# Rank loop of a graph network's edge sort: transposes wait for the high one-hots alone, low one-hots laid out value by column

**Profiler page.** One profiled execution on the slowest core, in us unless ns is written; L12 is line 12 of the kernel. 1 busy time (PEld: TensorE's weight loads), 2 busy tenths in 40 slices (PEclk: granted clock), 3 DMA queues, 4 the chain that ended last, 5 costly groups with the idle time before them and its releaser, 6 DMA issues.

```text
span 2697.3 us, 37130 instructions
## 1 busy us (share of the span) xinstructions
PE 1945.2 (72%) x10325; PEld 1579.0 (59%) x10325; DVE 1721.5 (64%) x6026; ACT 1107.3 (41%) x2943; POOL 1736.1 (64%) x1772
## 2 busy tenths in 40 slices
PE   6888888842476667752987878777776777777775
PEld 2555555532344444431875777777774777777775
DVE  8777777763589986668984454444546454444544
ACT  6444444420155555541114444444444444444441
POOL 3677777776777777750002777777772777777772
PEclk8555555555588777775997777777777777777775
DMA  2000000013222222330003444444452444444432
GB/s 88 4 5 5 5 5 5 5 29 98 76 79 77 77 78 76 81 43 0 2 2 107 130 127 131 128 131 129 127 122 81 131 126 131 127 130 131 126 118 33
DMA packets 114108, 209.39 MB, mean 78 GB/s; under 512 B 46138, under 2 KB 57212, under 8 KB 113532
## 3 DMA queue, kind: packets, MB, share of 16 engines
q0 software_dynamic: 69632, 146.42, 19.9%
q1 hardware_dynamic: 44284, 60.61, 7.3%
HBM read 193.30 MB, written 13.60 MB: 77 GB/s over the span
## 4 chain that ended last, share of the span: by engine, by line
POOL 46%; PE 19%; issue 17%; DVE 15%; DMA 3%; ACT 1%; DVEq 0%; POOLq 0%; SPq 0%
POOL arena L1350 19%; POOL kv L1350 12%; POOL kv L956 12%; PE PS L1217 5%; PE PS L631 5%; PE PS L608 2%; DVE arena L456 2%; POOL sorted_d L691 2%; DVE arena L541 2%; DVE arena L535 2%; DMA kv<-kv_d,S 1%; PE PS L628 1%; DVE arena L451 1%; PE PS L581 1%; PE PS L1453 1%
## 5 line engine op out<-in xcount | busy, mean ns | idle before, releaser
L1350 POOL DMA_INDIRECT arena<-kv_d,S x528 | 514.7, 975 | 160.9 <-issue 160.6
L1350 POOL DMA_INDIRECT kv<-kv_d,S x352 | 343.1, 975 | 326.9 <-DMA kv_d<-arena 220.2
L1453 PE MATMUL PS<-work,R 128*128 128x128 f32 x1760 | 507.2, 384 | 34.1 <-DVE work L1385 33.8
L1444 PE MATMUL PS<-arena,work 128*128 x1760 | 358.1, 367 | 236.8 <-DVE work L1369 224.5
L691 POOL DMA_INDIRECT sorted_d<-S,rows x416 | 416.0, 1000 | 170.6 <-issue 146.0
L956 POOL DMA_INDIRECT kv<-kv_d,S x440 | 429.2, 975 | 146.6 <-issue 127.1
L1444 PEld LDWEIGHTS PS<-arena,work 128*128 128x128 f32 x1760 | 308.0, 263 | 251.2 <-issue 251.0
L1453 PEld LDWEIGHTS PS<-work,R 128*128 128x128 f32 x1760 | 360.8, 254 | 53.6 <-issue 53.2
L1455 PEld LDWEIGHTS PS<-wts,R 128*128 128x128 f32 x1760 | 355.3, 250 | 0.0
L787 PE MATMUL PS<-kv,work 128*128 128x440 f16 x832 | 230.3, 437 | 140.8 <-DVE work L765 139.4
L1426 ACT ACTIVATE wts<-red 128x16 f32<-128x16 f32 x220 | 47.5, 216 | 639.7 <-DVE red L1377 639.7
(11 more groups left out here) (280 smaller groups left out, 3060.1 us busy)
## 6 DMA issues: line engine op xcount, KB each, us to landing
work<-segT_d SPq DMA_DIRECT2D x165, 256.0 KB, 3.3
kv<-kv_d,S POOLq DMA_INDIRECT x792, 2.6
arena<-kv_d,S POOLq DMA_INDIRECT x528, 2.8
sorted_d<-S,rows POOLq DMA_INDIRECT x416, 2.1
kv_d<-arena SPq DMA_DIRECT2D x12, 512.0 KB, 2.9
sorted_d<-S SPq DMA_DIRECT2D x1, 2200.0 KB, 7.8
S<-sorted_d SPq DMA_DIRECT2D x1, 2040.0 KB, 8.6
work<-in_edge_attr_dram SPq DMA_DIRECT2D x1, 1660.0 KB
```

The source lines that it names most:

```text
L1350: gp.indirect_dma_start(out=ring[s][:, j, :], out_offset=None, in_=kv1_d[l], in_offset=bass.IndirectOffsetOnAxis(ap=S1[:, t, 1:2], axis=0) ...
L1444: done = nc.tensor.matmul(banks[7][:, j * DM:(j + 1) * DM], RT[:, g % 2, j * P:(j + 1) * P], table[:, ds(blocks[g % 3][j] * (3 * DM), DM)] ...
L1453: nc.tensor.matmul(PS[:, ds(blocks[g % 3][j] * DM, DM)], R[:, s, j, :], vw[:, n % 3, j, :], start=False, stop=True, skip_group_check=True)
```

**Starting point.**

| | before |
|---|---|
| median time (lowest to highest of 3 runs) | 2701.12 us (2696.52 to 2707.3) |
| the profiled execution: its time, its span | 2699.1 us, 2697.3 us |
| busy share of the span: PE, PEld, DVE, ACT, POOL | 72%, 59%, 64%, 41%, 64% |
| 200 to 300 us (in the rank loop), busy of 100 us: PE, DVE, ACT, POOL | 88.59, 78.77, 46.31, 74.49 us |
| granted TensorE clock from 80 to 550 us | 0.50 (1.2 of 2.4 GHz) |
| 600 to 620 us, busy of 20 us: PE, DVE, ACT, POOL | 0, 0, 0, 15.14 us |

**Computes.**

```python
def reference(x, src, dst, edge_attr_8, ...):
    def _L0_gnn_ref(edge_features, e2e, attn_bias, Wq, ...):
        src_e, dst_e = (e2e[0], e2e[1])
        ...
        logits = jnp.sum(q_dst * k_src, axis=-1) * scale
        logits = logits + attn_bias
        attn = _segment_softmax(logits, dst_e, E)
        msg = v[src_e] * attn[..., None]
        out = jax.ops.segment_sum(msg, dst_e, num_segments=E)
        ...
    edge_index = jnp.stack([src, dst])
    h = jnp.maximum(_layernorm(x, axis=-1), 0.0)
    x = x + _L0_gnn_ref(h, edge_index, edge_attr_8, ...)
    h = jnp.maximum(_layernorm(x, axis=-1), 0.0)
    x = x + _L1_gnn_ref(h, edge_index, edge_attr_8, ...)   # two layers, 4 heads, width 128
    return x
```

**Modification.** The buffer of the low one-hots keeps, for each of 128 values, the four columns side by side, where before it kept for each column 128 values side by side. The comparison that fills it reads an iota that is stored in this layout, and the low digits as they lie in memory, repeated over the values by the outer dimension. TensorE's counts read their moving operand in steps of four elements, and so does VectorE's multiplication with the look-ups. The high one-hots get a semaphore of their own; the transposes wait for it, and the wait for the low ones stands ahead of the group's counts.

```diff
--- before.py
+++ after.py
@@ -151,7 +151,7 @@
         khi, klo = take(EC, dt=f16), take(EC, dt=f16)
         keyc = take(EC)
         A16 = take(2, EG, HI, dt=f16)
-        B16 = take(2, EG, P, dt=f16)
+        B16 = take(2, P, EG, dt=f16)
         AT = take(2, EG, P)[0:HI]
         diag = take(2 * EG, P, dt=f16)
         Hs = take(2, P + 3)[0:HI]
@@ -276,6 +276,7 @@
         s_oh = sem("s_oh")
         s_same = sem("s_same")
         s_pairs = sem("s_pairs")
+        s_high = sem("s_high")
         s_paired = sem("s_paired")
         s_ohu = sem("s_ohu")
         s_far = sem("s_far")
@@ -444,8 +445,6 @@
 
         iota_h = iota16[:, 0:HI].unsqueeze(1).to_broadcast([P, EG, HI])
 
-        iota_l = iota16[:, :].unsqueeze(1).to_broadcast([P, EG, P])
-
         def highs(to, g):
             cols = slice(g * EG, g * EG + EG)
             return nc.vector.tensor_tensor(to, iota_h, khi[:, cols].unsqueeze(2).to_broadcast([P, EG, HI]),
@@ -453,11 +452,11 @@
 
         def lows(to, g):
             cols = slice(g * EG, g * EG + EG)
-            return nc.vector.tensor_tensor(to, iota_l, klo[:, cols].unsqueeze(2).to_broadcast([P, EG, P]),
+            return nc.vector.tensor_tensor(to, iota_c, klo[:, cols].unsqueeze(1).to_broadcast([P, P, EG]),
                                            ALU.is_equal)
 
         def onehots(g, b):
-            highs(A16[:, b, :, :], g)
+            highs(A16[:, b, :, :], g).then_inc(s_high, 1)
             lows(B16[:, b, :, :], g).then_inc(s_oh, 1)
 
         def keys_vector(dve):
@@ -539,7 +538,7 @@
                     if k == 0:
                         dve.wait_ge(s_look, u + 1)
                     nc.vector.scalar_tensor_tensor(
-                        scr2[:, u % 2, k, :], LOOK[u % 2][:, k, 0:P], 1.0, B16[:, b, j, :], ALU.mult, ALU.mult,
+                        scr2[:, u % 2, k, :], LOOK[u % 2][:, k, 0:P], 1.0, B16[:, b, :, j], ALU.mult, ALU.mult,
                         accum_out=first[:, s, j:j + 1])
                     if k == 1:
                         nc.vector.tensor_copy(more[:, q % 2, s * EG + j - 1:s * EG + j + 1, :],
@@ -603,7 +602,7 @@
             nc.tensor.matmul(STARTS, above[0:HI, 0:HI], tiles_f, start=True, stop=True).then_inc(s_starts, 1)
 
             def transposes(g, b):
-                pe.wait_ge(s_oh, ROUNDS + g + 1)
+                pe.wait_ge(s_high, g + 1)
                 for j in range(EG):
                     done = nc.tensor.transpose(ATP[:, j, :], A16[:, b, j, :], ident16[:, :])
                 done.then_inc(s_at, 1)
@@ -617,12 +616,13 @@
                     pe.wait_ge(s_ge0, 1)
                     nc.tensor.matmul(BLOCKS0, ones[0:HI, :], ge0, start=True, stop=True).then_inc(s_blk0, 1)
                 pe.wait_ge(s_ats, g + 1)
+                pe.wait_ge(s_oh, ROUNDS + g + 1)
                 for k in range(EG // 2):
                     u = g * (EG // 2) + k
                     n = u % 2
                     pe.wait_ge(s_hs, u + 1)
-                    count(A16[:, b, 2 * k, :], B16[:, b, 2 * k, :])
-                    count(A16[:, b, 2 * k + 1, :], B16[:, b, 2 * k + 1, :]).then_inc(s_h, 1)
+                    count(A16[:, b, 2 * k, :], B16[:, b, :, 2 * k])
+                    count(A16[:, b, 2 * k + 1, :], B16[:, b, :, 2 * k + 1]).then_inc(s_h, 1)
                     since(pe, s_first, u - 1)
                     at = (2 * u) % (2 * EG)
                     nc.tensor.matmul(KEYS[n], ones16[:, :], diag[:, at:at + 2, :].rearrange("p a e -> p (a e)"),
```

**After the run.** Faster: a run takes 0.64% less time than it did.

The changed kernel takes 2684.92 us (median of 6 runs, 2680.93 to 2686.99), the kernel before 2701.29 us (6 runs): a ratio of 0.9936, 95% interval 0.9925 to 0.9947. The profiled spans, 2697.3 and 2681.2 us, differ by 16.1 us.

A forecast was written before the change was run, and what follows sets the result against it. It took GpSimd's scatters, not the rank loop, to bound the stage. Early waits for rows (6 us) and less slowed scatters (3 us) summed to 9 us, giving 2692 us, between 2681 and 2705 us.

The forecast's parts named there:

- What bounds the stage: Rank loop: GpSimd's scatters set the end, 20.2 us per 16 against the loop's 18.7 us, and run until 620 us.
- The loop's own saving: Rank loop: lows' comparison 689 to 450 ns; plain group 0.3 us less, one after rows 0.65 us; loop ends some 35 us earlier.
- The early waits for rows: GpSimd up to 117 us: shorter groups, 6 x 0.65 + 7 x 0.3, save 6 us of 9.7 us of waits.
- The slow scatters: GpSimd's scatters average 1000 ns against 960 undisturbed, 17 us in all; shorter vector comparisons give 3 us back.
- The way to the slower side: TensorE's and VectorE's reads in steps of four cost over 1.5 us a group beyond the saving: about 2735 us; slower, chance 0.09.

**Why the time fell by more than predicted.**

The prediction put the time at 2692 us, 9 us less, with a chance of 0.64 on no change and 0.27 on faster. It measured 2684.92 us, 16 us less (0.6%, and clear of noise: ratio 0.9925 to 0.9947). The direction held. One term of the sum was a third of its size, and the time lies within the range (2681 to 2705 us) because the range was wide, not because the sum was right.

**What bounds the stage: right.** It said that GpSimd's 416 scatters (its indirect DMAs, one for each column) and not the rank loop set the end of the sort, because 16 scatters take 20.2 us and the four groups of the loop that feed them 18.7 us. The loop went to 17.1 us for four groups and ended 42 us earlier (549.12 to 506.98 us); the last scatter started 15.76 us earlier (619.26 to 603.50 us). With the earlier transposes alone the loop was just as short, and the time did not move measurably (ratio 0.9994, 0.9985 to 1.0003).

**The loop's own saving: right.** It gave 0.3 us for a plain group and 0.65 us for one after rows; a plain group went from 4.40 to 4.07 us, one after rows from about 5.5 to about 4.9 us. Over 74 plain groups and 30 after rows these savings add up to 42 us, which is what was measured; the prediction's "some 35 us" does not follow from them, but nothing rests on it. VectorE's comparison that writes the low one-hots fell from 689 to 423 ns, against an estimate of 450 ns from the counting pass. The Trainium skill, page VectorE: DVE Perf Modes, section What auto-detection actually checks, says that the engine takes its mode of two elements a cycle (2x_1P) when every tensor is 16-bit with step 1. The trace agrees in direction: the same 512 elements went from 689 to 423 ns once no operand repeats an element along its inner dimension.

**The early waits for rows: right.** It expected the rows of the first 13 groups 6 us earlier. The last wait for rows ended at 117.48 us before and at 111.79 us after: 5.7 us. The waits themselves shrank by only 3.0 us (9.7 to 6.7 us in all), as the scatters ahead of the last one also finished earlier.

**The slow scatters: mis-sized, and this is the main cause.** The prediction saw that scatters averaged 1000 ns against 960 ns undisturbed and put 3 us of that back for shorter vector comparisons, without working the share out. After the last wait for rows, the time that scatters took beyond 0.96 us each fell from 13.9 to 4.3 us: 9.6 us, three times as much. What holds a scatter in the loop is VectorE's comparison of the low digits: a scatter that starts within it, past its first hundredths of a microsecond, cannot end sooner than about 0.83 us after the comparison does. The scatters come every 1.26 us or more, so a 689 ns comparison in each group caught many: those that started 0.1 to 0.2 us into it took 1.341 us. With a comparison of 423 ns those took 1.077 us, and one that started 0.3 us into it lost nothing (0.957 us). So a comparison shorter by 39% took away 69% of the excess. The trace of the kernel before could have given the size: 29 scatters after the last wait for rows were held by this comparison, for 10.2 us in all; an estimate that takes up to 0.266 us off each, the amount by which the comparison was shortened, gives 7.4 us.

The runs show it from three sides. The layout alone, with the transposes still behind the low one-hots, gave 0.9958 (0.9946 to 0.9970), 12.7 us less, and its scatters summed to 405.1 us. The earlier transposes alone left the comparison at its old length; 53 scatters of the loop took over 1.05 us where 38 did before, and the sum rose from 416.0 to 419.4 us. And with the whole change in place, the old comparison repeated once a group into a spare buffer, in a gap of VectorE, brought the time back to that of before (1.0001, 0.9992 to 1.0010; 420.8 us of scatters), while the loop kept its 17.2 us for four groups. Where in the comparison the scatters start depends on the loop's timing, and so does the excess; but with the late transposes the shorter comparison took it from 13.9 to 5.1 us, and with the early ones from 17.6 to 4.3 us.

The Trainium skill, page GPSIMD Engine Reference, section Key points, says that GpSimd shares its SBUF interfaces with VectorE and contends with instructions that have two SBUF inputs or run in a 2-port mode. The trace agrees: behind the loop, instructions of 1.83 us with two tensors stretched scatters to 1.95 and 2.02 us, and reductions of 1.82 us with one left them at 0.96 us. One tensor can hold as well: when a comparison of one tensor with a constant was added in the loop, all 14 scatters that started 0.04 to 0.29 us into it ended 0.83 to 0.84 us after it. In which mode that instruction ran, the trace does not say, and what in a scatter has to wait is not shown by any run here.

**The way to the slower side did not come.** Reads in steps of four were to cost over 1.5 us a group. VectorE's multiplication took 286 ns after 287, and TensorE's counts 300 ns after 308. The price of 2735 us does not follow from its terms either: 1.5 us in each of 104 groups is 156 us, and the loop ended only 70 us ahead of the last scatter, so the time would have been near 2790 us. The 1.5 us is what four groups together, not one, had in hand against their scatters (20.2 less 18.7 us).

**What to carry to other kernels.**

Where GpSimd issues indirect DMAs and sets the pace, the VectorE instructions that hold them are part of its cost, however far VectorE is from the critical path. Here these were comparisons with two SBUF tensors, and also a comparison of one tensor with a constant, but not reductions and not an instruction that reads one tensor from PSUM and one from SBUF. Count the DMAs that start inside such instructions, and shorten or move the instructions. Place the duration of each DMA against the start of the instruction that runs beside it before you size the loss, since an average of 1000 ns against 960 hides about a third of a microsecond on every tenth one. A loop shorter by 42 us was worth nothing measurable behind a stage that paces itself; what the same change does to the engine that sets the pace can be worth more.

**What had not been expected of the hardware.**

The hold is sharp: all 35 scatters that the 0.69 us comparison caught in the loop before ended 0.83 to 0.84 us after it, and so did scatters caught by instructions of 0.42 and 1.83 us. One scatter behind the loop does not follow this: it ended 1.15 us after the instruction in which it started.

VectorE's instruction can be held in its turn. In the kernel before, where a scatter started in the first 0.03 us of the lows' comparison, the scatter took its 0.96 us and the comparison 0.73 to 0.75 us and not 0.68. The added one-tensor comparison took 0.59 to 0.62 us where a scatter had started 0.56 to 0.59 us ahead of it, and 0.42 us in most other groups; the added two-tensor comparison, with a scatter as far ahead of it (5 groups), kept its 0.69 us.

The one-tensor comparison, of an fp16 tensor that repeats each element 128 times, took those 0.42 us for 512 elements; the two-tensor comparison with the same repeated operand took 0.69 us in the same place.

Ahead of every 113th scatter GpSimd pauses for about 3.0 us instead of 0.30, with no event in the profile that ends the pause (in the kernel after at 212.04, 357.91 and 504.40 us). Both kernels pay this alike.
